# Degree sums of a graph kernel moved from TensorE to VectorE, and u from VectorE to ScalarE

### What does this kernel compute?

```python
H = (adj != 0).astype(x.dtype)               # 16 x 512 x 512
w = adj.reshape(N, -1)[:, :C]                # first row of adj: the edge weights
xw = einsum('ncd,hd->nch', x, W)
Dn = einsum('nce,ne->nc', H, w)              # the degrees
Dn = where(Dn > 0, 1.0 / Dn, 0.0)
Be = H.sum(axis=1); Be = where(Be > 0, 1.0 / Be, 0.0)
m = Be[:, :, None] * einsum('nce,nch->neh', H, xw)
out = Dn[:, :, None] * einsum('nce,neh->nch', H, m) + b
# h = layer_norm(relu(conv1(layernorm(x)))) * gamma + beta;  y = conv2(h) + layernorm(x);  x = x + y
# x = x + fp8_linear(layernorm(x))
```

### What does the change do?

The 16 degree products of a graph and the preparation of their weights (load, transpose, three bf16 parts) go. Instead each graph's edge weights are loaded as one row broadcast to 128 partitions (two buffers), and VectorE multiplies each of the four mask tiles by it, summing along the row. u of graphs 1 to 15 is made by ScalarE, as scale times x plus shift, and GpSimd makes the shift with two more small instructions. ScalarE makes u and u_hi of graph n+1 ahead of xw_hi of graph n-1, and GpSimd takes u_lo ahead of xw_lo.

```diff
+            def fetch_w(g):
+                wait(sp, deg_sum_done, TILES * (g - 1))
+                sp.dma_start(w_row[g % 2], edge_w_dram[g].partition_broadcast(PART)).then_inc(w_in[g % 2], 16)
...
             sp.dma_start(b1_all[:, :], b1.partition_broadcast(PART)).then_inc(b1_in, 16)
+            fetch_w(0)
             transpose_mask(0)
...
             def x_inverse_std(g):
                 pool.wait_ge(x_moments, g + 1)
+                if g > 0:
+                    pool.wait_ge(u_done, TILES * g)
                 nc.gpsimd.tensor_tensor(x_var[:, :], x_mv[:, :, 1], eps_col[:, :], ALU.add).then_inc(x_var_done, 1)
+                if g > 0:
+                    nc.gpsimd.tensor_scalar(x_neg_mean[:, :], x_mv[:, :, 0], -1.0, 0.0, ALU.mult, ALU.add).then_inc(x_var_done, 1)
...
+                if g > 0:
+                    pool.wait_ge(x_rstd_done, g + 1)
+                    nc.gpsimd.tensor_tensor(x_shift[:, :], x_neg_mean[:, :], x_rstd[:, :], ALU.mult).then_inc(x_shift_done, 1)
...
@@ GpSimd, step(n)
+                if live(n + 1):
+                    u_low(n + 1)
                 if 0 < n < G:
                     xw_low(n - 1, 0)
                     xw_low(n - 1, 1)
-                if 0 < n < G:
-                    r_low(n, 0)
-                if live(n + 1):
-                    u_low(n + 1)
...
+            def make_u(g):
+                act.wait_ge(x_shift_done, g)
+                if g > 2:
+                    act.wait_ge(base_done, g - 1)
+                for t in range(TILES):
+                    nc.scalar.activation(u_of(g)[:, t, :], x1[:, g, t, :], ACT.Identity, bias=x_shift[:, t:t + 1], scale=x_rstd[:, t:t + 1]).then_inc(u_done, 1)
...
@@ ScalarE, step(n)
                     z_high(n, 1)
+                if 0 < n < G - 1:
+                    make_u(n + 1)
+                    u_high(n + 1)
...
                     r_high(n, 0)
-                if n > 0 and live(n + 1):
-                    u_high(n + 1)
...
+            def degree_sum(g, t):
+                dve.wait_ge(w_in[g % 2], 16 * (g // 2 + 1))
+                dve.wait_ge(H_done, g + 1)
+                wait(dve, deg_sum_done, TILES * g + t)
+                nc.vector.scalar_tensor_tensor(products[:, :], H[g % SLOTS][:, t, :], 1.0, w_row[g % 2], ALU.mult, ALU.mult,
+                                               accum_out=deg_sums[g % 2][:, t:t + 1]).then_inc(deg_sum_done, 1)
...
@@ VectorE, step(n)
                 if live(n):
                     make_h(n, 0)
                 if 0 < n < G - 1:
-                    make_u(n + 1)
+                    degree_sum(n + 1, 0)
+                    degree_sum(n + 1, 1)
                 if live(n):
                     make_h(n, 1)
+                if 0 < n < G - 1:
+                    degree_sum(n + 1, 2)
+                if live(n):
                     make_h(n, 2)
+                if 0 < n < G - 1:
+                    degree_sum(n + 1, 3)
...
@@ TensorE
-                for t in range(TILES):
-                    for k in range(TILES):
-                        ins = nc.tensor.matmul(d_bank(n)[:, W_PAD * t:W_PAD * (t + 1)], HT[n % SLOTS][:, t, k, :], edge_w[:, k, n, :],
-                                               start=(k == 0), stop=(k == TILES - 1))
-                ins.then_inc(d_psum, 1)
```

More of the change, by code:

```diff
@@ L47, in adjacency_gnn_then_fp8_ffn @@
     BOUND_FLOOR = 1e-15
-    W_PAD = 4
     U_STRIDE = D + 2
@@ L61, in sem @@
             return ctx.enter_context(nc.semaphore(name))
-        rows = sb("rows", [PART, 280], FP32)
+        rows = sb("rows", [PART, 296], FP32)
         taken = [0]
@@ L85, in adjacency_gnn_then_fp8_ffn @@
         ident = sb("ident", [PART, PART], FP32)
-        edge_w = sb("edge_w", [PART, TILES, G, W_PAD], BF16)
+        products = sb("products", [PART, C], BF16)
         H = [sb(f"H{s}", [PART, TILES, C], FP16) for s in range(SLOTS)]
@@ L115, in adjacency_gnn_then_fp8_ffn @@
         x_six, x_mv, x_var, x_rstd = small(TILES, 6), small(TILES, 2), small(TILES), small(TILES)
+        x_neg_mean, x_shift = small(TILES), small(TILES)
+        deg_sums = [small(TILES) for p in range(2)]
         count64, binv64, binv = small(TILES), small(TILES), [small(TILES) for p in range(2)]
@@ L133, in adjacency_gnn_then_fp8_ffn @@
         gamma_row, beta_row = early_v[:, 2048:2560], early_v[:, 2560:3072]
-        edge_rows = early_v[:, 3072:3584]
-        edge_cols, edge_rest, edge_rest2 = (early_v[:, 3584 + 64 * i:3648 + 64 * i].rearrange("p (k g) -> p k g", k=TILES) for i in range(3))
-        ffn_raw, wq_in, wq_rounder, wq_sum = (early_v[:, 3776 + 512 * i:4288 + 512 * i] for i in range(4))
+        ffn_raw, wq_in, wq_rounder, wq_sum = (early_v[:, 3072 + 512 * i:3584 + 512 * i] for i in range(4))
+        w_row = [early_v[:, 5120 + 512 * p:5632 + 512 * p] for p in range(2)]
         early_x = x1[:, G - 4:G, :, :].rearrange("p g k d -> p (g k d)")
@@ L184, in o_bank @@
             return bank[(p[1], p[2], p[3], z[0] if n < G else p[0])[t]]
-        edge_bank, amax_bank = bank[6], bank[6]
+        amax_bank = bank[6]
         w1T_banks = [bank[4], bank[7]]
@@ L200, in adjacency_gnn_then_fp8_ffn @@
         rT_lo_in = [sem(f"rT_lo_in{t}") for t in range(TILES)]
-        w1_in, w2_in, gamma_in, beta_in, b1_in, b2_in, ffn_in, edge_in = (
-            sem("w1_in"), sem("w2_in"), sem("gamma_in"), sem("beta_in"), sem("b1_in"), sem("b2_in"), sem("ffn_in"), sem("edge_in"))
+        w1_in, w2_in, gamma_in, beta_in, b1_in, b2_in, ffn_in = (
+            sem("w1_in"), sem("w2_in"), sem("gamma_in"), sem("beta_in"), sem("b1_in"), sem("b2_in"), sem("ffn_in"))
+        w_in = [sem(f"w_in{p}") for p in range(2)]
         ident_zero, ident_done, consts_done = sem("ident_zero"), sem("ident_done"), sem("consts_done")
-        edge_rows_zero, edge_rows_T, edge_copied, edge_rest_done, edge_w_done, setup_vec = (
-            sem("edge_rows_zero"), sem("edge_rows_T"), sem("edge_copied"), sem("edge_rest_done"), sem("edge_w_done"), sem("setup_vec"))
+        setup_vec, deg_sum_done, x_shift_done, ffn_amax_T = sem("setup_vec"), sem("deg_sum_done"), sem("x_shift_done"), sem("ffn_amax_T")
         w1_T, w1_hi_done, w1_done = sem("w1_T"), sem("w1_hi_done"), sem("w1_done")
@@ L219, in adjacency_gnn_then_fp8_ffn @@
             sem("p_psum"), sem("count_done"), sem("binv64_done"), sem("binv_done"), sem("m_hi_done"), sem("m_lo_done"))
-        d_psum, deg_steps, dinv1_done, dinv2_done = sem("d_psum"), sem("deg_steps"), sem("dinv1_done"), sem("dinv2_done")
+        deg_steps, dinv1_done, dinv2_done = sem("deg_steps"), sem("dinv1_done"), sem("dinv2_done")
         row_bound_done, h_scale_done, scale_sq_done, eps_row_done = (
@@ L293, in _ @@
             fetch_adj(1)
+            fetch_w(1)
             sp.dma_start(ffn_raw.rearrange("p (k d) -> p k d", k=DT), ffn_w.rearrange("(k p) d -> p k d", p=PART)).then_inc(ffn_in, 16)
@@ L306, in step @@
                     fetch_adj(n + 2)
+                    fetch_w(n + 2)
                 if n == 0:
@@ L347, in x_inverse_std @@
                 pool.wait_ge(x_moments, g + 1)
+                if g > 0:
+                    pool.wait_ge(u_done, TILES * g)
                 nc.gpsimd.tensor_tensor(x_var[:, :], x_mv[:, :, 1], eps_col[:, :], ALU.add).then_inc(x_var_done, 1)
-                pool.wait_ge(x_var_done, g + 1)
+                if g > 0:
+                    nc.gpsimd.tensor_scalar(x_neg_mean[:, :], x_mv[:, :, 0], -1.0, 0.0, ALU.mult, ALU.add).then_inc(x_var_done, 1)
+                pool.wait_ge(x_var_done, 2 * g + 1)
                 nc.gpsimd.tensor_tensor(x_rstd[:, :], x_var[:, :], minus_half[:, :], ALU.pow).then_inc(x_rstd_done, 1)
+                if g > 0:
+                    pool.wait_ge(x_rstd_done, g + 1)
+                    nc.gpsimd.tensor_tensor(x_shift[:, :], x_neg_mean[:, :], x_rstd[:, :], ALU.mult).then_inc(x_shift_done, 1)
             def u_low(g):
@@ L407, in r_low @@
                 nc.gpsimd.tensor_tensor(r_lo[:, t, :], h[:, t, :], r_hi[:, t, :], ALU.subtract).then_inc(r_lo_done, 1)
[L409 to L417, removed]
             x_inverse_std(0)
-            edge_weight_parts()
             u_low(0)
@@ L445, in step @@
                     xw_low(n - 1, 1)
-                if 0 < n < G:
-                    r_low(n, 0)
-                if live(n + 1):
-                    u_low(n + 1)
-                if n == 0:
-                    r_low(n, 0)
                 if live(n):
-                    for t in (1, 2, 3):
+                    for t in range(TILES):
                         r_low(n, t)
@@ L483, in _ @@
         def _(act):
-            act.wait_ge(edge_rows_zero, 1)
-            act.dma_start(edge_rows[0:G, :], edge_w_dram).then_inc(edge_in, 16)
             act.wait_ge(ident_done, 1)
             nc.scalar.activation(act_gate[:, 0:1], ident[:, 0:1], ACT.Copy)
+            def make_u(g):
+                act.wait_ge(x_shift_done, g)
+                if g > 2:
+                    act.wait_ge(base_done, g - 1)
```

(47 more changed lines are left out.)

### Where does the old version spend its time?

How to read it: one execution, slowest core, us unless ns; L and a number is a source line. 1 busy time by engine, 2 the same in 40 slices (tenths; PEclk the granted TensorE clock), 3 DMA queues, 4 the chain that set the end, 5 groups by cost and what they waited for, 6 DMA issues and landing times.

```text
span 485.9 us, 9933 instructions
## 1 busy us (share of the span) xinstructions
PE 444.4 (91%) x3484; PEld 326.7 (67%) x3484; DVE 398.2 (82%) x1113; ACT 305.2 (63%) x653; POOL 360.6 (74%) x379
## 2 busy tenths in 40 slices
PE   4889799999999999999999999999999999938863
PEld 3455476677777767686868686868686766826652
DVE  5777888989798888888888887878787766689995
ACT  2575656667675757585858575757585858437830
POOL 4567888878787878787878787878787865116884
PEclk9989999999999999999999999999999999988986
DMA  7964746856675957594749394748353313101995
GB/s 256 276 142 121 195 67 153 152 153 152 131 174 136 169 126 171 120 185 100 192 82 234 64 229 77 184 76 187 61 148 47 84 34 67 24 0 19 203 234 236
DMA packets 112848, 66.34 MB, mean 137 GB/s; under 512 B 103952, under 2 KB 104848, under 8 KB 110752
## 3 DMA queue, kind: packets, MB, share of 16 engines
q1 hardware_dynamic: 111472, 60.97, 53.7%
q0 software_dynamic: 1296, 4.72, 5.2%
q10 hardware_dynamic: 32, 0.03, 0.0%
HBM read 27.43 MB, written 13.11 MB: 83 GB/s over the span
## 4 chain that ended last, share of the span: by engine, by line
PE 73%; DVE 14%; issue 4%; POOL 4%; ACT 3%; DMA 1%; SPq 1%; DVEq 0%; POOLq 0%; ACTq 0%
PE banks L1093 11%; PE banks L1220 6%; PE banks L1221 5%; PE banks L1164 5%; PE banks L1147 5%; PE banks L1166 5%; PE banks L1165 5%; PE banks L1182 5%; PE banks L1183 5%; PE banks L1172 5%; PE banks L1174 5%; PE banks L1173 5%; PE banks L1148 5%; DVE r_parts L1054 3%; DVE H L1050 2%
## 5 line engine op out<-in xcount | busy, mean ns | idle before, releaser
L407 POOL TENSOR_TENSOR r_parts<-h,r_parts 128x512 f16<-128x512 f32 x64 | 75.6, 1182 | 26.2 <-ACT r_parts L525 24.5
L510 ACT ACTIVATE v<-x,rows 128x256 f32<-128x256 f32 x64 | 34.5, 588 | 67.4 <-POOL rows L399 67.4
L1164 PE MATMUL banks<-w_hi,rT_hi 128*128 128x256 f16 x256 | 69.8, 273 | 2.4 <-DVE x L847 1.2
L1165 PE MATMUL banks<-w_lo,rT_hi 128*128 128x256 f16 x256 | 69.8, 273 | 0.0
L1166 PE MATMUL banks<-w_hi,rT_lo 128*128 128x256 f16 x256 | 69.8, 273 | 0.0
L1093 PE MATMUL banks<-u_hi,H 128*128 128x257 f16 x256 | 58.8, 287 | 2.1 <-POOL u_lo L355 2.1
L403 POOL TENSOR_TENSOR rT_lo<-rT_hi,rT_lo 128x512 f16<-128x512 f32 x30 | 35.3, 1177 | 29.2 <-ACT rT_lo L515 29.1
L1093 PE MATMUL banks<-u_lo,H 128*128 128x256 f16 x256 | 57.0, 277 | 0.0
L1220 PE MATMUL banks<-m_hi,HT 128*128 128x256 f16 x240 | 53.4, 273 | 1.9 <-DVE m_lo L819 1.7
L1182 PE MATMUL banks<-rT_lo,H 128*128 128x256 f16 x240 | 53.3, 273 | 1.3 <-POOL rT_lo L403 1.2
L1221 PE MATMUL banks<-m_lo,HT 128*128 128x256 f16 x240 | 53.3, 273 | 0.0
(11 more groups left out here) (188 smaller groups left out, 1219.8 us busy)
## 6 DMA issues: line engine op xcount, KB each, us to landing
v<-in_adj_dram SPq DMA_DIRECT2D x16, 1024.0 KB, 6.5
x<-in_x_dram SPq DMA_DIRECT2D x16, 512.0 KB, 7.2
out_dram<-x SPq DMA_DIRECT2D x16, 512.0 KB, 7.9
out_dram<-x POOLq DMA_DIRECT2D x9, 512.0 KB, 6.6
v<-in_L_gnn_W_dram SPq DMA_DIRECT2D x2, 512.0 KB, 5.6
rT_hi<-r_parts SPq DMA_TRANSPOSE x64, 4.3
rT_lo<-r_parts SPq DMA_TRANSPOSE x64, 2.4
b_all<-in_L_gnn_b_dram SPq DMA_DIRECT2D x1, 256.0 KB, 7.6
```

What stands on the lines that cost most here:

```text
L407: nc.gpsimd.tensor_tensor(r_lo[:, t, :], h[:, t, :], r_hi[:, t, :], ALU.subtract).then_inc(r_lo_done, 1)
L1164: nc.tensor.matmul(dst, rT_hi[:, t, k, :], w2_hi[:, k, :], start=(k == 0), stop=False)
L1165: nc.tensor.matmul(dst, rT_hi[:, t, k, :], w2_lo[:, k, :], start=False, stop=False)
```

### How long did it take before?

| | before |
|---|---|
| median of 3 runs | 485.46 us |
| the profiled execution, its span | 488.07 us, 485.9 us |
| TensorE busy | 444.4 us (91%) |
| VectorE busy | 398.2 us (82%) |
| ScalarE busy | 305.2 us (63%) |
| GpSimd busy | 360.6 us (74%) |
| chain that ended last | TensorE 73%, VectorE 14% |
| degree products on TensorE | 256 in all, 8.7 us busy |

### Faster or slower?

Change in run time: +3.5%.

The kernel became slower: 502.23 us (median of 4, 501.42 to 503.17) against 484.94 us beside it on the same chip (median of 4), ratio 1.035 with a 95% interval of 1.0328 to 1.0372, which is 17.3 us. The traced execution has a span of 500.0 us against 485.9 us. The traces thus hold 14.1 of the 17.3 us; the traced execution of before was, at 488.07 us, itself 3.1 us over this median. Two executions that ran far longer than the others of the same kernel are set aside in the ratios and not read: one of 1173.73 us with short passes in all graphs, and the traced one of the kernel with the old order in step 1 alone, 772.16 us at a granted clock of 0.562.

What follows compares the result with a forecast made beforehand. From about 60 us on TensorE was taken to set the pace, 25 us a graph. Start +3.4 and +1.8, clock +0.7, steady graphs -1.4 gave +4.5 us: 490.0 us, range 486.8 to 493.0.

Steps and rivals of the forecast that it cites:

- The swap of four u passes for four 128x512 passes on VectorE is about even: On VectorE, four u passes give way to four 128x512 passes, estimated by the h row at 0.7 us each: about even.
- The start pays for the order and for u on ScalarE, +3.4 us in graph 1's step and +1.8 us one step earlier: At the start, u and u_lo of graph 2 ahead of xw delay TensorE, +3.4 us; graph 1's u, shift and load, about +1.8.
- the +1.8 us: One step before graph 1's: u of graph 1 by ScalarE, shift and the edge-weight load before it cost about 1.8 us more.
- the sum: Whole kernel: +3.4 +1.8 +0.7 -1.4 = +4.5 us.
- A longer pause may cost clock, 0.7 us: At the start, a longer pause of TensorE may also cost clock, 0.7 us.
- The 16 removed products give 0.1 of their 0.4 us per graph, because TensorE then waits for m_lo: TensorE, each graph: without the products it reaches the node sums' fourth mask row early and waits; 0.1 of 0.4 us gained.
- the 1.4 us gain of the sum: Steady graphs: 14 x 0.1 = 1.4 us gained, for a VectorE chain that starts a little earlier.
- the m_lo wait of 1.75 us that vanished: Start, graph 1's step: a later wait of 1.75 us vanishes, which leaves +3.4 us.

### Why was the prediction wrong?

The forecast was slower, 490.0 us in a range of 486.8 to 493.0; measured were 502.2 us. The side was right, the size was not: +4.5 us was forecast and +17.3 us came.

**The main cause is the degree passes on VectorE: their own work is longer than that of the u passes they replace, and on top of it they stand still beside GpSimd.** With all of them cut to 16 columns and nothing else changed the kernel took 491.2 us instead of 502.2; up to 1.6 of these 11 us may be a better clock in graph 1's step. The short passes still stood still (694 ns in the mean, 0.16 to 0.18 us alone), so the 11 us are the price of the 512 columns on top of the standstill. A pass over 512 columns takes 0.69 us alone, and took 2.5 to 2.6 us in graph 1, where GpSimd ran its two 128x1024 additions; with these two additions moved away, all four passes took 0.67 to 0.69 us. By that graph 2 started 4.2 us earlier, but the kernel won only 1.3 us (500.9 us), since one of the moved additions then stood ahead of GpSimd's other work a step later. A pass over 16 columns still took 2.01 and 2.34 us there, and ended with GpSimd's instruction. The pass reads two operands from SBUF, the mask and the weight row. The h, m_lo and z_lo passes take one of theirs from PSUM and kept their times beside GpSimd (h 741 ns before, 744 after). The Trainium skill, SBUF — State Buffer, section Who interferes with whom, says that a VectorE instruction with two SBUF inputs contends with a GpSimd instruction that reads SBUF, and that this contention is an exclusive lock. The traces agree: the 16-column passes ended 0.03 to 0.04 us after the additions. No run put one of a pass's two operands into PSUM, so that the second SBUF operand is what brings the standstill rests on this comparison and on the page.

The steps one by one:

- *The swap of four u passes for four 128x512 passes on VectorE is about even.* This step failed. The estimate of 0.7 us a pass, taken from the h pass, is right for a pass alone and wrong for the mean, 1.11 us and 0.08 us for reading out the sum. The h pass was the wrong neighbour, since it reads PSUM. The row of before that could have warned was at hand: u on VectorE, a plain 128x256 pass from SBUF to SBUF, took 0.41 us in the first two graphs and 0.66 us in the mean in the others, where one of 1.25 us ran beside a GpSimd subtraction and ended 0.15 us after it. In a steady graph the four degree passes took 4.15 us in place of 2.27 us, in the mean of all graphs 4.4 in place of 2.6.
- *The start pays for the order and for u on ScalarE, +3.4 us in graph 1's step and +1.8 us one step earlier.* As a total for the u part this held: with u moved alone the kernel took 491.0 us, +5.1 us over before, with one wait of 5.9 us ahead of the first layer-2 edge sums; and with the old order in step 1 alone the changed kernel got back about 4 us. The split did not hold: of the +1.8 us, graph 1's edge sums showed 0.05 us with u moved alone and 0.8 us in the full change. What the sum had no term for were the four degree passes of graph 1, which stand ahead of z_lo and of the inverse degrees and took 7.0 us. TensorE waited 3.9 us for z_lo, a wait that wasn't there in this step before.
- *A longer pause may cost clock, 0.7 us.* Mis-sized, and no row had been given for it. Behind the pauses of 3.9 and 4.9 us the granted clock was 0.63 and 0.51 (the lower level, 1.2 GHz), and the two stretches lost about 1.7 and 2.7 us.
- *The 16 removed products give 0.1 of their 0.4 us per graph, because TensorE then waits for m_lo.* The mechanism held. In a steady graph three waits of 0.07, 0.20 and 0.20 us stand where the products had stood. With the passes all but gone a graph took 24.73 us against 24.85 before, 0.12 us less, and 24.77 us with u moved alone and the products kept, so that the products themselves were worth 0.04 us. In the full change this gain is outweighed by the longer VectorE work: 25.17 us, 3.9 us over twelve graphs in place of the 1.4 us gain of the sum.

Up to graph 2 the pieces add up to the 11.1 us seen there: graph 1's edge sums start 0.8 us later, the wait for z_lo is +3.9, that for xw_lo 4.9 for 1.1, the clock +4.4, less the m_lo wait of 1.75 us that vanished, 11.15 us. Put down to the two parts of the change, the runs say 5.1 us for u with its order and 11 to 12 us for the 512 columns of the passes. The standstill has no price of its own in this split: it is seen in the 4.2 us by which graph 2 started earlier with the two additions moved.

In a steady graph the four passes take 4.15 us, of which 2.8 us are their own length by the 0.69 us of a pass alone and about 1.4 us standstill beside xw_lo and r_lo. The standstill alone costs nothing there: with 16 columns the four still took 2.6 us, most of it standstill, and a graph took 24.73 us. What stays open is whether the 512 columns without the standstill would cost anything there, as no run took the standstill away. That the extra weight loads (4 MB in all) have no part in it wasn't tested by itself; the kernel with 16-column passes makes the same loads and comes out level with u alone, with up to 1.6 us of clock in its favour.

### What carries over to other kernels?

Work that fills the time in which the pacing engine would wait anyway is free, however needless it looks; before taking 0.4 us off such an engine, see whether its next operand would be there 0.4 us earlier. Cost a VectorE pass by a row with the same sources, not only the same size: when all its operands lie in SBUF, look at what GpSimd runs in that stretch, and keep such passes off a chain beside large GpSimd instructions. And where work goes into a loop, price the first full step by itself: here it held 11 of the 15 us that the traces show up to graph 15, because what is prepared one graph ahead in the loop is made there on the spot, and the clock can fall on top of the pause.

### What did the runs show of the hardware that was not expected?

- A 128x16 pass of VectorE with two SBUF operands takes 0.18 us alone and up to 2.34 us beside a 128x1024 addition of GpSimd; it ends with that addition. In the steady graphs, passes of 512 columns that met a GpSimd subtraction ended 0.54 to 0.56 us after it.
- The hold works in both directions: GpSimd's 128x512 subtractions rose from 1182 to 1324 ns (r_lo) and from 1177 to 1325 ns (xw_lo) beside the new passes; with the passes cut to 16 columns they took 1159 and 1157 ns.
- A sum along the row costs VectorE a second instruction, 77 ns in the mean in the kernel after (4.9 us for 64).
- One wait of 3.9 us was followed by a stretch at 0.63 and one of 4.9 us by a stretch at 0.51 of the clock, while the waits of 1.1 and 1.75 us in the same step of the kernel before were followed by full clock. The length of the wait alone doesn't order them: one step earlier 2.14 us (before) was followed by 0.57, and 3.20 us (16-column passes) by full clock.
